# Two first-pass tiles behind the values in each step of the attention loop

### What does this kernel compute?

```python
def _L0_gnn_ref(node_features, adjacency_matrix, Wq, Wk, Wv, Wo, bo):
    q, k, v = ...                      # (b, h, n, d), d = 16
    scores = jnp.einsum('bhqd,bhkd->bhqk', q, k) / jnp.sqrt(jnp.float32(d))
    mask = adjacency_matrix[:, None, :, :] > 0
    scores = jnp.where(mask, scores, jnp.float32(-1000000000.0))
    w = jax.nn.softmax(scores, axis=-1)
    ctx = jnp.einsum('bhqk,bhkd->bhqd', w, v)
    ...
    return ctx @ Wo + bo

x = x + _L0_gnn_ref(_layernorm(x, axis=-1), adj, ...)
x = x + _L0_ffn_ref(_layernorm(x, axis=-1), ...)
```

### What was edited?

In every half n from 1 to 14 the 26 first-pass tiles of the next half go two by two behind the fourth score tile of the steps, at u = 3, 7, ... 51. In all halves `values` goes from the end of a step's last u to the place right behind its score tile, ahead of the first-pass tiles, the transposes of the maxima and the ring's other work of that u. The order of the first-pass tiles, the six leading ones, and the other engines' code stay as they are, but VectorE takes its tiles from the same `first_pass_at`, so its other work, which stands at fixed u, has other tiles ahead of it.

```diff
--- before.py
+++ after.py
@@ -114,8 +114,9 @@
         if n == 0:
             for i in range(min(U1, u * U1 // 52), min(U1, (u + 1) * U1 // 52)):
                 yield n + 1, i
-        elif u % 2 == 0 and u <= 50:
-            yield n + 1, len(LEAD) + u // 2
+        elif u % HPG == HPG - 1 and u <= 51:
+            for i in range(2):
+                yield n + 1, len(LEAD) + 2 * (u // HPG) + i
     if n + 2 < HALVES and u in LEAD:
         yield n + 2, LEAD.index(u)
 
@@ -751,18 +752,18 @@
                 for u in range(U2):
                     if n < HALVES:
                         scores(n, u)
+
+                    if u % HPG == HPG - 1:
+                        if u >= HPG and n < HALVES:
+                            values(n, u // HPG - 1)
+                        elif u < HPG and n > 0:
+                            values(n - 1, STEPS - 1)
                     for m, i in first_pass_at(n, u):
                         first_pass(m, i)
                     if u == NEG_AT and n + 1 < HALVES:
                         negmax_rows(n + 1)
                     for stage, a in ring_after(n, u):
                         beside(stage, a)
-
-                    if u % HPG == HPG - 1:
-                        if u >= HPG and n < HALVES:
-                            values(n, u // HPG - 1)
-                        elif u < HPG and n > 0:
-                            values(n - 1, STEPS - 1)
             for stage, a in ring_last():
                 beside(stage, a)
```

### What did one profiled run look like?

How to read it: one execution, slowest core, us unless ns; L and a number is a source line. 1 busy time by engine, 2 the same in 40 slices (tenths; PEclk the granted TensorE clock), 3 DMA queues, 4 the chain that set the end, 5 groups by cost and what they waited for, 6 DMA issues and landing times. The chain is left out here.

```text
span 1598.6 us, 29541 instructions
## 1 busy us (share of the span) xinstructions
PE 1386.8 (87%) x10472; PEld 759.4 (48%) x10472; DVE 926.7 (58%) x2192; ACT 840.7 (53%) x1709; POOL 753.9 (47%) x618
## 2 busy tenths in 40 slices
PE   3379999999999999999999999999945999899700
PEld 2034455455455555545555554555523666566500
DVE  5477766766676676767667677876023333233452
ACT  5025666566566666656656666666732555455400
POOL 5432644272365337137534633375641720177386
PEclk9569999999999999999999999999977999899955
DMA  4989218016212711711350271051122432244332
GB/s 141 173 307 151 70 58 130 31 60 88 73 54 60 120 34 63 101 49 64 71 105 28 74 111 33 30 193 49 57 80 83 128 95 77 73 121 127 90 102 72
DMA packets 122928, 144.90 MB, mean 91 GB/s; under 512 B 13600, under 2 KB 87968, under 8 KB 122784
## 3 DMA queue, kind: packets, MB, share of 16 engines
q1 hardware_dynamic: 114592, 126.21, 33.3%
q0 software_dynamic: 8192, 16.79, 3.3%
HBM read 92.62 MB, written 50.33 MB: 89 GB/s over the span
## 5 line engine op out<-in xcount | busy, mean ns | idle before, releaser
L874 DVE CUSTOM_DVE_ANT_0 dump<-s_ps,mask 128x1024 bf16<-128x1024 f32 x512 | 622.0, 1224 | 303.0 <-PE s_ps L632 226.6
L783 ACT ACTIVATE probs<-st_ps 128x512 f32<-128x512 f32 x1024 | 578.8, 597 | 347.0 <-PE st_ps L605 347.0
L486 POOL TENSOR_SCALAR mask<-adj_in 128x1024 bf16<-128x1024 int32 x64 | 232.9, 3640 | 447.4 <-issue 245.2
L605 PEld LDWEIGHTS st_ps<-identb,mask 128*128 128x128 bf16 x4096 | 317.6, 98 | 175.5 <-issue 11.8
L605 PE MATMUL st_ps<-identb,mask 128*128 128x128 bf16 x4096 | 398.0, 219 | 0.0
L601 PE MATMUL st_ps<-qpack,kpack 120*128 120x512 bf16 x1024 | 394.1, 385 | 2.5 <-issue 2.5
L632 PE MATMUL s_ps<-kpack,qpack 96*128 96x512 bf16 x1024 | 317.2, 393 | 45.9 <-DVE rowmax L874 23.0
L619 PE MATMUL pv_ps<-probs,vbuf 128*32 128x512 f32 x2048 | 275.9, 606 | 0.0
L601 PEld LDWEIGHTS st_ps<-qpack,kpack 120*128 120x128 bf16 x1024 | 99.0, 97 | 265.1 <-ACT probs L783 189.7
L1137 POOL DMA_INDIRECT y_rows<-ys_dram,slot x128 | 138.8, 1085 | 162.2 <-POOLq L164 101.7
L1288 DVE TENSOR_TENSOR hidden<-h_ps,silu 128x256 f32<-128x256 f32 x160 | 67.9, 424 | 198.8 <-ACT silu L1267 198.8
(11 more groups left out here) (115 smaller groups left out, 1168.8 us busy)
## 6 DMA issues: line engine op xcount, KB each, us to landing
adj_in<-in_adj_dram SPq DMA_DIRECT2D x64, 512.0 KB, 3.6
parts_dram<-area SPq DMA_DIRECT2D x32, 384.0 KB, 2.6
qpack<-parts_dram SPq DMA_DIRECT2D x48, 256.0 KB, 9.2
kpack<-parts_dram SPq DMA_DIRECT2D x48, 256.0 KB, 18.9
x_in<-xs_dram SPq DMA_DIRECT2D x160, 64.0 KB, 1.9
ys_dram<-y SPq DMA_DIRECT2D x160, 64.0 KB, 1.5
xs_dram<-wide SPq DMA_DIRECT2D x1, 6144.0 KB, 19.1
x<-in_x_dram SPq DMA_DIRECT2D x8, 512.0 KB, 7.2
```

The source lines that it names most:

```text
L486: nc.gpsimd.tensor_scalar(mask[:, n % MASKS, q, :], adj_in[:, tile % ADJ_RING, :], 0.0, MASKED, ALU.is_le, ALU.mult).then_inc(mask_done, 1)
L605: last = nc.tensor.matmul(out[:, qt * P:(qt + 1) * P], mask[:, n % MASKS, qt, kt * P:(kt + 1) * P], t.identb[:, :], start=False, stop=(qt ...
L783: nc.scalar.activation(probs[:, u % P_RING, :], src, ACT.Exp, scale=SCALE).then_inc(drained, 1)
L874: nc.vector.tensor_tensor_reduce(out=dump[:, k % 2, :], in0=s1_ps[:, k % S1_SLOTS, :], in1=mask[:, n % MASKS, qt, :], scale=1.0, scalar=-3e38,
```

### How long did it take before?

| | |
|---|---|
| median of 3 runs | 1602.58 us (1600.6 to 1603.54) |
| the profiled execution, its time | 1600.36 us |
| its span | 1598.6 us, mean granted clock 0.933 |
| TensorE busy, matmuls | 1386.8 us, 87% |
| VectorE busy | 926.7 us, 58% |
| ScalarE busy | 840.7 us, 53% |
| GpSimd busy | 753.9 us, 47% |

### What was expected?

TensorE was taken to set the time in the attention loop. Boundary +10 us, hold +10 us and -3 us given back made 1602.6 + 17 = 1619 us, rounded down to 1618, 8 in 10 between 1607 and 1626.

### Faster or slower?

The edit cost 2.0% of the run time.

The change made the kernel slower: 1629.3 us (median of 4 runs, 1623.77 to 1632.49) against 1601.59 us (4 runs), a ratio of 1.0197 with a 95% interval of 1.0167 to 1.0228, so 27 to 37 us, where 1618 us with a range of 1607 to 1626 had been forecast. The two medians by themselves stand 27.7 us, 1.73%, apart; so the loss is 28 us by the medians and 31 us by the ratio. The execution profiled after took 1629.28 us, that of before 1600.36 us.

What follows compares the result with a forecast made beforehand.

Steps and rivals of the forecast that it cites:

- the sum of 17 us: Attention loop: the boundary's +10 us, the hold's +10 us and -3 us given back, carried to the kernel's end.
- what changes is how long VectorE may lag behind: Attention loop: the change acts through VectorE's permitted lag before one of two first-pass banks stops TensorE.
- VectorE's hold at the statistics: Even halves, pair of u = 35: TensorE waits some 4.8 us instead of 2.85; five halves, +10 us.
- A plain step neither wins nor loses: Attention loop: a step stays about 3.74 us, four score tiles in 2.87 plus two first-pass tiles of 0.44.
- The boundary at u = 51/52: Tile of u = 52 waits 0.75 us for the new pair's first bank in each of 13 halves, +10 us.
- Given back: Values run ahead of the transposes of the negated maxima, and the routing half's waits shrink: -3 us.
- The strongest other way: Pair at u = 3 absorbs VectorE's lag, 16.7 us of waits halve, boundary wait stays hidden: 1594 us; faster had 0.08.

### Why was the prediction wrong: both waits were found, the rest was put at nothing?

The direction, slower, was right, and so were the two places where TensorE waits; the sum of 17 us was too small against 28 us by the medians and 31 by the ratio. Two steps of it failed. One is the sentence that what changes is how long VectorE may lag behind: everything else was put at nothing, and the work between score tiles cost 5.3 us and the half clock after stalls, by an estimate from the traces, up to 3.7 us more than before. The other is the size of the term for VectorE's hold at the statistics: the added waits in its five halves were put at 10 us and came to 3.4 us in the trace, while by the timed runs the whole loss by way of the hold is 15 to 19 us.

**What made the kernel slower is VectorE's lag against two first-pass banks.** With the tiles in pairs, TensorE waits 28.8 us for them in place of 14.6. With the values moved alone and the tiles spaced as before, the kernel took 1605.7 us (ratio 1.0014, no difference). With the last pair of each half taken apart (its two tiles at u = 48 and 50) the changed kernel took 1618.0, 11.3 us less by the medians and 17 by the ratios. With VectorE's statistics moved behind the pair of u = 31 it took 1605.7, 23.6 us less by the medians and 28 by the ratios; the same move gave the kernel before 9.0 us, so 15 to 19 us of that belong to the change. With both edits it took 1591.2 us, 0.2% above the kernel before with the same move of the statistics (1588.0 us).

**A plain step neither wins nor loses: right.** It takes 3.74 us before and after, and four exponentials in a row keep pace (2.06 us for four).

**The boundary at u = 51/52, +10 us: right, a little small.** The prediction set 2.05 us of need against 1.30 us of spacing. The trace shows the tile of u = 52 starting at 660.76, 2.11 us behind the pair at 658.65. The step took 5.41 us where 4.63 fit (0.78 us longer, 0.64 of it shown as idle), and taking the pair apart gave back 0.94 us a half: the 0.78 and another 0.14 at u = 55, where the transposes of the maxima wait for VectorE's reduction of the late tile (that step took 3.67 us and falls to 3.53). That is 12 us in 13 halves of the trace, where the timed runs gave 11 to 17.

**The hold at the statistics, +10 us in five halves: the right chain, the wrong size.** VectorE stands at the statistics of u = 30 until GpSimd has added the attention to x, and that waits for two of the next masks, behind a load of the adjacency matrix. The pair of u = 31 is queued behind it, and TensorE stops at the pair of u = 35. The prediction put this wait at 4.8 us instead of 2.85 in each of five halves, by the rows of one half. The waits of the five were 2.2 to 2.9 us before, 2.6 in the mean, and 3.4, 4.7, 3.7, 1.3 and 3.0 us after, 3.2 in the mean. The second bank, forecast 0.75 us later, cost 0 to 0.54 us of wait. And the pair did not ask for its banks some 2 us ahead of the statistics each time, but anywhere from 2.6 us ahead to 1.3 us behind, as the end of the hold isn't fixed within a half: GpSimd's wait for the load was 21.88 to 22.57 us in the five halves of before, and 22.21, 23.50, 22.29, 19.56 and 21.28 us after. Counted with what follows a wait, as the time of the steps from u = 28 to 43 above their usual length, the five halves went from 18.8 to 24.2 us, +5.4. Half 12, in which the routing tables are made and which was left out of the five, adds 3.7 (1.6 before, 5.3 after). So the +9.2 us of the two profiled executions are near the forecast +10 by luck. The timed runs give more: with the statistics moved in both kernels the change cost 12 us by the ratios, with them in place 31, so about 19 us by way of the hold, or 15 by the medians. Which of these is nearer to the typical run stays open.

**Left out: the clock.** A stall was priced by its length alone. After the stall of 3.50 us at 567.8 TensorE went on at a granted clock of 0.53, 1.2 GHz for most of 3.6 us, and after the longest one (4.69 us) score tiles started 0.85 us apart in place of 0.44, for 5.5 us at 0.50:

```profile
429.16 2.18 PE L633 MATMUL s_ps<-kpack,qpack 96*128 96x512 bf16 x4 [4.69 <-DVE rowmax L875]
431.13 0.63 PE L602 MATMUL st_ps<-qpack,kpack 120*128 120x512 bf16 x1
...
431.98 0.64 PE L602 MATMUL st_ps<-qpack,kpack 120*128 120x512 bf16 x1
```

The Trainium skill, in "TensorE: Matmul & The Clock Gate" under "HAM oscillation — how this bites in real kernels", describes waits between bursts of matmuls after which the next burst begins at the half rate; these rows agree. The kernel before had such stretches too (at 284.65, 420.56 and 831.09), three to the changed kernel's four, and shorter. Where a stall was followed by half clock, the half lost 1.6 to 2.9 us on top of the idle time, and elsewhere 0.2 to 0.9 us. Of the hold's +9.2 us, 5.4 are idle time (20.1 us in place of 14.6) and 3.7 such losses; that the clock makes nearly all of the 3.7 is an estimate from these differences.

**Left out: the work between score tiles, +5 us.** Of each half, 0.38 us are neither wait nor clock. They lie in the steps with float32 work in the ring of three PSUM banks: 4.18 became 4.20 with the turned heads, 5.04 became 5.15 and 4.60 became 4.65 with projections, while plain steps stayed at 3.74. With the pairs and the old place of the values the same steps take the same 4.20, 5.15 and 4.65; with the values moved alone they don't, and what is added there, 0.09 us a half, lies behind u = 43. In the pairs' order such work stands between two score tiles, where a first-pass tile had stood ahead of it; that this neighbour is the reason is read from the order alone and was not tested by itself. In 14 halves the 0.38 comes to 5.3 us.

**Given back, -3 us: right in size, in part by luck.** The rest of the loop is 2.6 us shorter; the wait of 1.03 us ahead of the transposes of the maxima in the first half is gone, and the second (1.06 us) is gone too. But the first was only 0.23 us long in the kernel with the pairs and the old place of the values, whose order in that half is that of before, so 0.8 us of the gain is the one execution profiled.

**The strongest other way, 1594 us, did not happen.** The first pair of a half, at u = 3, does find its banks free, but the waits lie at u = 35 and u = 52.

In sum, 12.2 + 9.2 + 5.3 - 2.6 = 24.1 us in the loop, where 10 + 10 - 3 = 17 had been forecast; the spans differ by another 4.8 us. Of that, 2.9 us lie ahead of the loop's first values and 1.9 behind its last, in code that the change hardly touches. Over the eight kernels profiled the first values started anywhere between 116.7 and 121.2 us, and the part behind the last took 427.7 to 431.0 us, both with no relation to the kernel's time, so this part is taken as scatter of single executions. It was not tested by a run.

### What carries over to other kernels?

With two buffers between a producer and a consumer, count the time from the first tile of a burst to the next tile that needs its buffer, at every place where bursts meet other tiles and not only in the steady step: here 1.30 us were given where 2.11 were needed. A consumer that runs its program in order should stand at a wait for another engine only after it has emptied the buffers: moving the wait for GpSimd by two positions, behind the pair, was worth 23.6 us in the changed kernel by the medians, and 9.0 us (0.54%) even in the kernel before. And on the engine that sets the time a stall of some microseconds is charged twice, once as idle time and once, where the clock falls, as half clock after it.

### What did the hardware show that was not expected?

- The half clock after a stall depends on more than its length here. After a stall with 2.59 us of shown idle time the kernel before went on at full clock at 557.62 and at half clock at 830.26 (matmuls of 512 columns took 0.38 and 0.63 us). The changed kernel went on at full clock after 2.50 us (848.77) and at half clock after 2.37 (987.65), 3.43, 3.50 and 4.69 us.
- One step's float32 work between two score tiles cost 0.02 us for four transposes and up to 0.11 us for a step with two such pieces, against the same work behind a first-pass tile.
